# Between the edges and the nodes of a graph layer: filling products on TensorE, an early gelu table, and one group's statistics moved ahead

**Trace summary.** One profiled execution on the slowest core, in us unless ns is written; L12 is line 12 of the kernel. 1 busy time (PEld: TensorE's weight loads), 2 busy tenths in 40 slices (PEclk: granted clock), 3 DMA queues, 4 the chain that ended last, 5 costly groups with the idle time before them and its releaser, 6 DMA issues.

```text
span 1278.4 us, 23593 instructions
## 1 busy us (share of the span) xinstructions
PE 1108.6 (87%) x5668; PEld 866.2 (68%) x5668; DVE 1021.6 (80%) x5029; ACT 900.8 (70%) x1967; POOL 1124.2 (88%) x1193
## 2 busy tenths in 40 slices
PE   1988874534069999999999999999999999999998
PEld 1888874534047777777777777777777777777775
DVE  3999992536078888889888898988889888888882
ACT  1333330112059989898989999999999998999985
POOL 5777888886659999999999999999999999999995
PEclk9877777666579999999999999999999999999999
DMA  8995443333312322222222222232222222222220
GB/s 298 410 355 122 74 63 49 38 39 28 28 58 75 100 75 93 82 95 80 88 87 85 90 77 98 76 100 75 101 75 100 75 95 80 83 91 83 92 76 34
DMA packets 79308, 125.30 MB, mean 98 GB/s; under 512 B 16333, under 2 KB 30285, under 8 KB 79170
## 3 DMA queue, kind: packets, MB, share of 16 engines
q1 hardware_dynamic: 58636, 105.31, 24.3%
q0 software_dynamic: 17600, 13.12, 7.4%
q10 hardware_dynamic: 2934, 5.35, 1.3%
HBM read 65.29 MB, written 58.46 MB: 97 GB/s over the span
## 4 chain that ended last, share of the span: by engine, by line
PE 68%; POOL 13%; DMA 10%; issue 6%; DVE 2%; SPq 1%; ACT 1%; POOLq 0%; DVEq 0%
PE ps_h L890 20%; PE ps_y L905 13%; POOL aggregate_table L378 11%; PE ps_g L949 7%; PE ps_a L936 6%; PE ps_zy L872 6%; DMA aggregate_table<-fill_rows 6%; PE ps_y L902 3%; PE ps_y L901 3%; PE ps_y L900 3%; PE ps_x L872 3%; DMA aggregate_table<-sums,where_i 3%; PE ps_g L946 2%; POOL xs L364 1%; DMA xn<-x_dram 1%
## 5 line engine op out<-in xcount | busy, mean ns | idle before, releaser
L493 ACT ACTIVATE hT<-ps_h,bf_all 128x512 f32<-128x512 f32 x392 | 270.8, 692 | 1.5 <-PE ps_h L890 1.1
L394 POOL TENSOR_TENSOR hT_lo<-hT,hT_hi 128x512 fp32r<-128x512 f32 x196 | 247.1, 1281 | 3.3 <-ACT hT_hi L498 3.3
L426 POOL TENSOR_SCALAR xn<-x,r,nb 128x128 f32<-128x128 f32 x392 | 201.5, 526 | 19.8 <-POOL nb L420 19.8
L378 POOL DMA_INDIRECT aggregate_table<-sums,where_i x100 | 161.1, 1611 | 46.4 <-issue 28.9
L905 PE MATMUL ps_y<-hT,wf 128*128 128x512 f32 x392 | 200.4, 593 | 1.3 <-ACT hT L493 1.3
L411 POOL TENSOR_TENSOR r<-var,neg_half 128x8 f32<-128x8 f32 x98 | 162.1, 1654 | 21.4 <-DVE var L759 15.8
L890 PE MATMUL ps_h<-xT_hi,wf_hi 128*128 128x512 f32 x392 | 171.8, 438 | 0.6 <-DVE xT_lo L748 0.6
L890 PE MATMUL ps_h<-xT_lo,wf_hi 128*128 128x512 f32 x392 | 155.8, 398 | 0.0
L815 DVE SCALAR_TENSOR_TENSOR z<-w,r,tab 128x128 f32<-128x128 f32 x392 | 121.3, 368 | 42.8 <-DMA tab<-aggregate_table 42.1
L890 PE MATMUL ps_h<-xT_hi,wf_lo 128*128 128x512 f32 x392 | 155.2, 396 | 0.0
L498 ACT ACTIVATE hT_hi<-ps_h,bf_all 128x512 fp32r<-128x512 f32 x196 | 134.2, 685 | 0.0
(11 more groups left out here) (119 smaller groups left out, 2689.8 us busy)
## 6 DMA issues: line engine op xcount, KB each, us to landing
aggregate_table<-fill_rows SPq DMA_DIRECT2D x25, 1024.0 KB, 13.0
xn<-x_dram SPq DMA_DIRECT2D x98, 256.0 KB, 3.1
tab<-aggregate_table SPq DMA_DIRECT2D x98, 256.0 KB, 2.9
out_dram<-y SPq DMA_DIRECT2D x98, 256.0 KB, 2.1
attr<-edge_attr_dram ACTq DMA_DIRECT2D x20, 256.0 KB, 3.7
aggregate_table<-sums,where_i POOLq DMA_INDIRECT x100
attr<-edge_attr_dram SPq DMA_DIRECT2D x4, 256.0 KB, 3.6
xs<-x_dram,src_i POOLq DMA_INDIRECT x64, 6.2
```

What stands on the lines that cost most here:

```text
L378: nc.gpsimd.indirect_dma_start(table, bass.IndirectOffsetOnAxis(where_i[k][:, j:j + 1], 0), sums[k][:, j, :], None, compute_op=ALU.add).th ...
L394: nc.gpsimd.tensor_tensor(hT_lo[:, c, :], hT[:, c, :], hT_hi[:, c, :].bitcast(f32), ALU.subtract).then_inc(n_gelu_lo, 1)
L426: last_xn2 = nc.gpsimd.tensor_scalar(xn2[g.slot(2)][:, j, :], x2[g.slot(2)][:, j, :], r3[:, j:j + 1], nb3[:, j:j + 1], ALU.mult, ALU.add)
L493: nc.scalar.activation(hT[:, c, :], ps_h[c % 3][:, :], ACT.Gelu, bias=bf1_all[:, c:c + 1]).then_inc(n_gelu, 1)
```

**Timings so far.**

| what | us |
|---|---|
| median of three runs | 1281.17 (1278.71 to 1283.01) |
| the profiled execution: its time, its span | 1280.1, 1278.4 |
| busy: PE, POOL, DVE, ACT | 1108.6, 1124.2, 1021.6, 900.8 |
| last scatter issue ends, its data landed | 349.55, 351.36 |
| first z products | 354.20 to 355.35 |
| first ps_h product starts | 372.34 |
| spacing of ps_h products at half clock, at 374 | 0.43 |
| a later turn, from one first ps_h to the next (420.20 to 429.40) | 9.2 |
| between: x2 (L735), raw (L740), xT_lo (L748) each | 0.69, 0.86, 0.69 |
| r (L418) start to xn (L426) end, first group | 366.11 to 369.77 |
| gelu table load on ACT (L493) | 373.60 to 374.88 |

**Computes.**

```python
h = jnp.maximum(layernorm_plain(x), 0.0)        # u, then h in the kernel
# one graph layer on h:
xn = layernorm(h, g1, b1)
msg = jax.nn.relu(xn[src] + edge_attr)          # 12500 edges
aggr = jax.ops.segment_sum(msg, dst, num_segments=N)
t = (1.0 + eps_gin) * xn + aggr                 # z in the kernel
t = jax.nn.relu(t @ Wg1 + bg1) @ Wg2 + bg2      # ps_a, aT, ps_g
x2 = h + t
xn2 = layernorm(x2, g2, b2)
f = jax.nn.gelu(xn2 @ Wf1 + bf1, approximate=False) @ Wf2 + bf2
return x + x2 + f
```

**Patch.** TensorE issues 20 products into a free bank (ps_h2) once all scatters but those of the last step have landed, before its node turns, and 8 more in the turn in which group 0 is at norm2, ahead of its wait for xn2. ScalarE runs one gelu of a column before its node turns, which loads the table there. In that same turn, VectorE takes the statistics of x2 of group 0 directly after x2, ahead of those of group 2, and GpSimd does r3, nb and xn2 of group 0 first, then the residual sum, then r12 of group 2. All other turns keep their order.

```diff
@@ scalar
             act.wait_ge(prep, 6)
+            nc.scalar.activation(gelu_first[:, :], bf2_col[:, 0:1], ACT.Gelu)
             node_turns(act, period)
@@ gpsimd (residual, powers12 and normalise_x2 hold the old statements, each its own)
             def period(mean, norm, gin, norm2, mlp):
+                first = norm2 is not None and norm2.low == 0
+                if first:
+                    normalise_x2(norm2)
                 if norm2:
...
+                    residual(norm2)
                 if norm:
...
+                    powers12(norm)
+                if norm2 and not first:
+                    normalise_x2(norm2)
                 if mlp:
                     for c in range(SPLIT):
                         low_part(mlp, c)
@@ vector (stats_of_x2 and spread_of_x2 hold the old statements)
             def period(mean, norm, gin, norm2, mlp):
+                first = norm2 is not None and norm2.low == 0
                 if norm2:
...
                     nc.vector.tensor_tensor(x2[g.slot(2)][:, :, :], ps_g[:, :].rearrange("p (j f) -> p j f", j=TILES), h[g.slot(2)][:, :, :], ALU.add).then_inc(n_x2, 1)
+                if first:
+                    stats_of_x2(norm2)
+                    spread_of_x2(norm2)
                 if norm:
...
+                if norm2 and not first:
+                    stats_of_x2(norm2)
+                if norm2 and not first:
+                    spread_of_x2(norm2)
                 if mean:
@@ tensor
                 if norm2:
                     g = norm2
+                    if g.low == 0:
+                        keep_awake(8)
                     pe.wait_ge(n_xn2, g.done())
...
             pe.wait_ge(parts_ready, 2)
+
+            def keep_awake(count):
+                for _ in range(count):
+                    nc.tensor.matmul(ps_h[2][:, :], wf1_hi[:, 0:P], wf1_hi[:, :], start=True, stop=True)
+
+            pe.wait_ge(scattered, 16 * TILES * (STEPS - 1))
+            keep_awake(20)
             node_turns(pe, period)
```

More of the change, by code:

```diff
@@ L183, in gnn_layer @@
         yT = sb("yT", [P, ROWS])
+        gelu_first = sb("gelu_first", [P, 1])
         y = [sb(f"y{k}", [P, TILES, P]) for k in range(2)]
@@ L394, in low_part, with residual, powers12 @@
                 nc.gpsimd.tensor_tensor(hT_lo[:, c, :], hT[:, c, :], hT_hi[:, c, :].bitcast(f32), ALU.subtract).then_inc(n_gelu_lo, 1)
+            def residual(norm2):
+                g = norm2
+                pool.wait_ge(n_x2, g.done())
+                if g.low >= XR:
+                    pool.wait_ge(n_y, g.done(back=XR))
+                nc.gpsimd.tensor_tensor(res[g.slot(XR)][:, :, :], xn[g.slot(XR)][:, :, :], x2[g.slot(2)][:, :, :], ALU.add).then_inc(n_res, 1)
+            def powers12(norm):
+                g = norm
+                pool.wait_ge(n_var2, g.done())
+                k = g.slot(2)
+                if g.low >= 2:
+                    pool.wait_ge(n_z, g.done(back=2))
+                    pool.wait_ge(n_h, g.done(back=2))
+                nc.gpsimd.tensor_tensor(r12[k][:, :], var12[k][:, :], neg_half[:, :], ALU.pow).then_inc(n_r12, 1)
@@ new lines, in normalise_x2 @@
+            def normalise_x2(norm2):
+                g = norm2
+                pool.wait_ge(n_var3, g.done())
+                if g.low >= 1:
+                    pool.wait_ge(n_xn2, g.done(back=1))
+                nc.gpsimd.tensor_tensor(r3[:, :], var3[:, :], neg_half[:, 0:TILES], ALU.pow).then_inc(n_r3, 1)
+                pool.wait_ge(n_r3, g.done())
+                nc.gpsimd.tensor_tensor(nb3[:, :], neg3[:, :], r3[:, :], ALU.mult).then_inc(n_nb3, 1)
+                pool.wait_ge(n_nb3, g.done())
+                if g.low >= 2:
+                    pool.wait_ge(n_psx, g.done(back=2))
+                nc.gpsimd.nop(nofuse=True)
+                for j in range(TILES):
+                    last_xn2 = nc.gpsimd.tensor_scalar(xn2[g.slot(2)][:, j, :], x2[g.slot(2)][:, j, :], r3[:, j:j + 1], nb3[:, j:j + 1], ALU.mult, ALU.add)
+                last_xn2.then_inc(n_xn2, 1)
@@ L404, in period @@
-                if norm:
[L405 to L427, removed]
@@ L724, in finish, with stats_of_x2, spread_of_x2 @@
                 nc.vector.tensor_tensor(y[k][:, :, :], ps_zy[:, :].rearrange("p (j f) -> p j f", j=TILES), res[g.slot(XR)][:, :, :], ALU.add).then_inc(n_y, 1)
+            def stats_of_x2(norm2):
+                dve.wait_ge(n_x2, norm2.done())
+                for j in range(TILES):
+                    last_raw = nc.vector.bn_stats(raw3[:, j, :], x2[norm2.slot(2)][:, j, :])
+                last_raw.then_inc(n_raw3, 1)
+            def spread_of_x2(norm2):
+                dve.wait_ge(n_raw3, norm2.done())
+                nc.vector.nop(nofuse=True)
+                for j in range(TILES):
+                    last_mv = nc.vector.bn_aggr(mv3[:, j, :], raw3[:, j, :])
+                last_mv.then_inc(n_mv3, 1)
+                dve.wait_ge(n_mv3, norm2.done())
+                nc.vector.tensor_scalar(neg3[:, :], mv3[:, :, 0], -1.0, None, ALU.mult)
+                nc.vector.tensor_scalar(var3[:, :], mv3[:, :, 1], LN_EPS, None, ALU.add).then_inc(n_var3, 1)
             def period(mean, norm, gin, norm2, mlp):
+                first = norm2 is not None and norm2.low == 0
                 if norm2:
```

**After the run.** The kernel needs nearly the same time, 0.23% more.

| | before | after |
|---|---|---|
| median, us (20 runs of each) | 1282.24 (1278.46 to 1285.89) | 1284.67 (1281.75 to 1289.4) |
| ratio | | 1.0023, 95% interval 1.0013 to 1.0033 |
| the profiled execution: time, span | 1280.1, 1278.4 | 1286.41, 1284.6 |

A forecast was written before the change was run, and what follows sets the result against it. At the seam a chain of dependent steps bounds the kernel, then TensorE from the first ps_h product on. Delay +2.5 and clock -1.0 sum to +1.5 us, so 1282.7 us; range 1278.5 to 1286.

The forecast's parts named there:

- The term of the delay: At the seam: GpSimd's late powers move the z products from 368.23 to 371.3, so xT_lo ends 2.5 us later.
- The term of the clock: First ps_h products on TensorE: eight fillings give back 1 us, of at most 1.9 us lost at half clock.
- The way to slower: Clock drops in the new hole through more ps_h products, GpSimd hands its delay on: about 1286 us; chance of slower 0.15.
- The twenty filling products ahead of the node stage: Before the first z: they last at most 8.6 us, leave TensorE idle for 5 us, and gain nothing.
- The early gelu table: On ScalarE: the 1.28 us load leaves its path, but TensorE had other products meanwhile, so 0.

**Why the prediction was right on the whole, and wrong in a term.**

**Verdict.** The forecast was 1282.7 us, most likely within 0.3%, by a delay of 2.5 us and 1.0 us of clock given back. Against the 1281.17 us of before that is +1.5 us; measured is a ratio of 1.0023 (1.0013 to 1.0033), +1.7 to +4.2 us. The direction and the cause were right; the size was too small, +1.5 us against about +2.9 by the repeated runs and +2.14 by the traces (from the first z, the graph layer's input formed on VectorE once the edges are summed, to TensorE's first product of the second mlp turn). The delay was taken 0.7 us too long and the clock term 1.4 us too favourable. These two misses offset each other in part, and to that extent the near hit is luck.

**The main cause: the order on GpSimd makes TensorE start late.** To normalise the first new value (x2 of group 0) early, GpSimd puts off the powers of group 2, which the z products of that group need. VectorE works in program order and has z ahead of x2 of the next group, a set of statistics, and xT_lo (the low part of the normalised, transposed x2 of group 0), on which the first ps_h product, TensorE's first of the mlp stage, waits. From the first z to that product it was 18.14 us before and 19.91 after, although the normalised value was ready 1.7 us sooner. With the new order alone, no filling products and no early table, it was 19.99, and the kernel's ratio was 1.0016 (1.0005 to 1.0028). With GpSimd's residual sum of group 0 put a turn later, so that it no longer stood ahead of those powers, it was 18.69; there the powers still ran behind the normalisation, and VectorE waited 1.23 us for them.

**The term of the delay, 2.5 us: right in kind, mis-sized.** The forecast let the late powers push the end of xT_lo back by 2.5 us. The first ps_h product, which waits for it, came 1.8 us later. The powers ended 16.7 us after the first z and not 17.1 as forecast, since a small product on GpSimd took 0.20 and not 0.37 us and steps overlapped, and VectorE's way from z to the end of xT_lo took 3.1 and not 3.5 us.

**The term of the clock, 1.0 us back: the step that failed.** The forecast counted on the eight filling products to give back 1.0 of the 1.9 us that half clock cost the first ps_h products before. It saw the new idle stretch of over 3 us (3.38 measured) behind them and expected the clock to be low for part of those products, yet took half of the possible gain. Nothing came back: the granted clock was 1.00 in the stretch around 375 us, 0.75 in the next 2 us and 0.50 at the first ps_h product, which is half speed, and it was 0.54 still at 382 to 384. Half clock lasted about 4.9 us from the first ps_h product on, by these shares, against 3.7 before. The turn from there took 11.24 us against 10.87, so the term was +0.4, not -1.0. With TensorE kept busy through that idle stretch by 14 more products, it took 9.21 us, and the kernel's ratio was 1.0007 (0.9996 to 1.0019). The Trainium skill says in "TensorE: Matmul & The Clock Gate", What's actually happening, that "the default state is throttled, and activity releases the throttle", between 1.2 and 2.4 GHz. The traces agree: 0.50 and 1.00, low behind idle stretches. The way to slower that the forecast named had two parts. The first, a clock low through more ps_h products than before, happened. The second, a delay that GpSimd hands on to later turns, doesn't show: from the second turn to the end it was 894.38 us against 895.19.

**The twenty filling products ahead of the node stage: worth nothing, as forecast.** They ended 6.1 us before the first z, 352.99 to 359.07, and the clock was at 0.50 when z came: the transposes of z took 1.11 us, 1.09 before. With only the eight others, in the old order, the first ps_h product came 17.69 us after the first z, against 17.59 with all of them.

**The early gelu table: worth nothing here, as forecast, but for a reason that holds only at half clock.** With the new order alone, so with the late table load, the first mlp turn took 11.46 us against 11.24 in the change, and the clock rose later in that trace (0.50 against 0.54 at 382 to 384 us, 0.86 against 1.00 at 384 to 386), so the load isn't seen as the reason. In the old order with the eight fillings, at full clock, the load of 1.28 us stood in the chain, and the early load was worth 0.8 us by the traces (9.90 and 9.11). The repeated runs don't confirm that: the ratios are 0.9984 (0.9972 to 0.9997) without the early load and 0.9988 (0.9978 to 0.9999) with it.

**What the additions were worth.** The filling products and the table load in the old order shorten the seam, from the first z to the second turn's first ps_h, from 29.01 to 26.70 us, and the ratio is 0.9988 (0.9978 to 0.9999). The new order costs 2.44 alone. Together they don't cancel out but cost 2.14, because the new order opens a second idle stretch behind the filled one. So the change loses by its reordering, which also undoes what its fillings bring.

**What stays open.** The seam explains +2.14 us of the 2.9 measured, and lies inside the interval. Whether the rest is chance or a slightly longer edge stage can't be told. The first z came at 359.07 us in the profiled run of the change and at 354.20 before, but at 354.61 in a variant that had all additions and at 358.98 with the new order and none of them, so the additions aren't the evident reason. The whole times of the variants that fill the idle stretch or move the residual sum, 1.0007 (0.9996 to 1.0019) and 1.0008 (0.9996 to 1.0020), overlap the change's 1.0013 to 1.0033: what each is worth rests on one trace of each. VectorE's early statistics without GpSimd's new order weren't tried. Where the residual sum came a turn later, VectorE had done its work ahead of the late z 14.3 us after the first z, and that z had started at 14.0 before. The input of the powers was ready at 11.8 us, so that with their 1.65 us they could have been there at 13.4. An estimate of the early statistics' own price from this trace is 0.3 us at most.

**What to carry to other kernels.**

A step moved ahead of others' work on one engine has a price: look up who waits for the work that it passes, and follow that engine's program order to the end. Here a value 1.7 us earlier made the first large product 1.8 us later. Filling products pay only if they reach up to the next real product; one idle stretch left behind them took almost the whole gain away, and two changes that are +2.4 and -2.3 us alone were +2.1 together.

**What the runs showed of the hardware that was not expected.**

**GpSimd's two-operand sum holds some VectorE instructions up.** With the powers put ahead of the residual sum, z ran beside that sum (128x512, two tiles of SBUF), and the first of its four products lasted 1336 ns, past the sum's end, where the others took 339. In the changed kernel VectorE's neg, 128x4 elements from one tile, took 1.13 us beside the same sum (373.07 to 374.20, the sum 372.88 to 374.17). That cost nothing there, since VectorE still waited 1.45 us for the powers afterwards. With the sum a turn later it took 0.17:

```profile
368.67 0.17 DVE L830 TENSOR_SCALAR neg<-mv 128x4 f32<-128x4 f32 x1
```

Not everything is held up: in the changed kernel the statistics of u took 0.86 us for four (377.47 to 378.33) beside the next residual sum (377.63 to 378.90), as they do elsewhere.

The Trainium skill states in "SBUF — State Buffer", Who interferes with whom, that a VectorE instruction with two SBUF inputs contends with a GpSimd instruction that reads SBUF. The z products beside the residual sum agree, with 2.12 against 1.14 us. But z beside GpSimd's xn, which reads one tile, was hardly slowed: 1.21 us in the kernel before (1.31 in its next turn), and 1.21 in the old order with the eight fillings, where z lies wholly inside xn:

```profile
368.90 2.05 POOL L428 TENSOR_SCALAR xn<-x,r,nb 128x128 f32<-128x128 f32 x4 [0.19 <-POOL nb L422]
...
369.41 1.21 DVE L837 SCALAR_TENSOR_TENSOR z<-w,r,tab 128x128 f32<-128x128 f32 x4
```

There the measurement decides: the loss depends on what GpSimd runs. Moving a step on GpSimd moves such collisions too. With the powers ahead of the residual sum, the one with z cost about 1 us of the 1.2 that this order had gained.
